# A decoder's second cross attention: three wide-query chunks for four, exponentials read from the PSUM bank, rotary additions on GpSimd

## What was changed

The self-paired chunk is computed once, as the third; its sine product is made by two multiplications over 64 partitions, each reading the other half of the bank. Three chunks a head rotate over four banks. GpSimd makes all three additions. VectorE writes the negated maximum only; ScalarE reads the scores' bank directly, in eight exponentials of 64 elements with that maximum as bias, each with its sum accumulated, so the subtraction and the sum on VectorE go. Bank 7 and `e_sm` are released by other semaphores accordingly, and the weights and tables are laid out anew.

```diff
-        W_Q, W_KCQ, W_QR, W_KR = 0, 1024, 2048, 2432
+        W_Q, W_KCQ, W_QR, W_KR = 0, 1024, 1792, 2176
...
+        def chunk_bank(b, a, c):
+
+            return (2 * QC * b + QC * a + c) % 4
...
             def add(n, a):
-                for c in range(QC - 1):
-                    pool.wait_ge(e_rot, ROT * n + 2 * c + 2)
+                for c in range(QC):
+                    pool.wait_ge(e_rot, ROT * n + (2, 4, ROT)[c])
                     nc.gpsimd.tensor_tensor(e_p[:, a, c, :], e_p[:, a, c, :], e_t2[:, c, :], ALU.add)\
                         .then_inc(e_pd, 1)
...
-                for c in (0, 3, 1, 2):
-                    if above(n, 1) and c in (0, 1):
-                        pe.wait_ge(e_rot, ROT * (n - 1) + (2, 2 * QC)[c])
-                    first = W_KCQ + a * 4 * P + c * P
-                    last = mm3(pe, banks[:, c, :], weights(hp % 2, 0, first, P), weights(hp % 2, 1, first, P),
+                for c in range(QC):
+                    if c == CX and above(n, 2):
+                        pe.wait_ge(e_rot, ROT * (n - 1))
+                    if c == CY and above(n, 1):
+                        pe.wait_ge(e_rot, ROT * (n - 1) + 4)
+                    first = W_KCQ + a * QC * P + c * P
+                    last = mm3(pe, banks[:, chunk_bank(b, a, c), :], weights(hp % 2, 0, first, P), weights(hp % 2, 1, first, P),
                                eq_hi[:, a, :], eq_lo[:, a, :], True, True)
                     last.then_inc(e_big, 1)
...
             def scores(u):
-                pe.wait_ge(e_pd, 2 * (QC - 1) * (u + 1))
-                pe.wait_ge(e_rot, ROT * 2 * (u + 1))
+                pe.wait_ge(e_pd, 2 * QC * (u + 1))
                 pe.wait_ge(e_gd, u + 1)
...
-                    pe.wait_ge(e_cent, u)
+                    pe.wait_ge(e_exp, u)
...
             def exps(u):
                 act.wait_ge(e_cent, u + 1)
-                nc.scalar.activation(e_sm[:, :, :, :], e_sm[:, :, :, :], ACT.Exp).then_inc(e_exp, 1)
+                if not isinstance(u, int) or u:
+                    act.wait_ge(e_back, u)
+                probs = e_sm[:, :, :, :].rearrange("p t a l -> p (t a) l")
+                for g in range(ST * 2):
+                    last = nc.scalar.activation(probs[:, g, :], banks[:, 7, bass.ts(g, LK)], ACT.Exp, bias=sm_max[:, g:g + 1],
+                                                accum_out=sm_sum[:, g:g + 1])
+                last.then_inc(e_exp, 1)
...
-            def rotate(u, a):
+            def rotate(hp, b, a):
+                u = B * hp + b
                 n = 2 * u + a
+                low, high = slice(0, P // 2), slice(P // 2, P)
+                x, y, z = (banks[:, chunk_bank(b, a, c), :] for c in range(QC))
+
+                def cosine(c, chunk):
+                    nc.vector.tensor_tensor(e_p[:, a, c, :], chunk, e_cos[:, c, :], ALU.mult).then_inc(e_rot, 1)
+
+                def sine(c, chunk):
+                    if above(n, 1):
+                        vec.wait_ge(e_pd, QC * (n - 1) + c + 1)
+                    nc.vector.tensor_tensor(e_t2[:, c, :], chunk, e_sin[:, c, :], ALU.mult).then_inc(e_rot, 1)
+
                 if not isinstance(u, int) or u:
                     vec.wait_ge(e_s, u)
-                for c in range(QC):
-                    if c < 2:
-                        vec.wait_ge(e_big, 4 * n + 2 * c + 1)
-                    nc.vector.tensor_tensor(e_p[:, a, c, :], banks[:, c, :], e_cos[:, c, :], ALU.mult).then_inc(e_rot, 1)
...
-                    nc.vector.tensor_tensor(e_t2[:, c, :], banks[:, QC - c, :], e_sin[:, QC - 1 - c, :], ALU.mult)\
-                        .then_inc(e_rot, 1)
-                vec.wait_ge(e_rot, ROT * n + 2 * QC)
-                nc.vector.tensor_tensor(e_p[:, a, QC - 1, :], e_p[:, a, QC - 1, :], e_t2[:, QC - 1, :], ALU.add)\
-                    .then_inc(e_rot, 1)
+                vec.wait_ge(e_big, QC * n + 1)
+                cosine(CX, x)
+                vec.wait_ge(e_big, QC * n + 2)
+                sine(CX, y)
+                cosine(CY, y)
+                sine(CY, x)
+                vec.wait_ge(e_big, QC * n + 3)
+                cosine(CZ, z)
+                if above(n, 1):
+                    vec.wait_ge(e_pd, QC * (n - 1) + CZ + 1)
+                for to, of in ((low, high), (high, low)):
+                    nc.vector.tensor_tensor(e_t2[to, CZ, :], z[of, :], e_sin[of, CZ, :], ALU.mult).then_inc(e_rot, 1)
...
-                step.link(nc.vector.tensor_reduce(top, scores, AX.X, ALU.max))
-                if not isinstance(u, int) or u:
-                    vec.wait_ge(e_back, u)
-                nc.vector.tensor_tensor(probs, scores, top.unsqueeze(2).to_broadcast([P, groups, LK]), ALU.subtract)\
-                    .then_inc(e_cent, 1)
+                nc.vector.tensor_reduce(sm_max[:, 0:groups], scores, AX.X, ALU.max, negate=True).then_inc(e_cent, 1)
...
                 vec.wait_ge(e_exp, u + 1)
-                step.link(nc.vector.tensor_reduce(total, probs, AX.X, ALU.add))
                 step.link(nc.vector.reciprocal(total, total))
```

More of the change, by code:

```diff
@@ L1666, in build @@
         ROT = 2 * QC + 1
+        CX, CY, CZ = range(QC)
         ITEM = 640
-        W_Q, W_KCQ, W_QR, W_KR = 0, 1024, 2048, 2432
+        W_Q, W_KCQ, W_QR, W_KR = 0, 1024, 1792, 2176
         e_raw = [at(f"e_raw{i}", (66, 68.5, 180, 203)[i], [ITEM], F32) for i in range(4)]
@@ L1885, in unit @@
                     elif bank == 7 and b == 2:
-                        pe.wait_ge(e_cent, b - 1)
+                        pe.wait_ge(e_exp, b - 1)
                     tensor_turn(pe, 3, tile, bank, 2)
@@ L2110, in centre @@
                 groups = ST * 2
-                probs = e_sm[:, :, :, :].rearrange("p t a l -> p (t a) l")
                 scores = banks[:, 7, :].rearrange("p (g l) -> p g l", l=LK)
-                top = sm_max[:, 0:groups]
                 vec.wait_ge(e_turn, u + 1)
-                step.link(nc.vector.tensor_reduce(top, scores, AX.X, ALU.max))
-                if not isinstance(u, int) or u:
-                    vec.wait_ge(e_back, u)
-                nc.vector.tensor_tensor(probs, scores, top.unsqueeze(2).to_broadcast([P, groups, LK]), ALU.subtract)\
-                    .then_inc(e_cent, 1)
+                nc.vector.tensor_reduce(sm_max[:, 0:groups], scores, AX.X, ALU.max, negate=True).then_inc(e_cent, 1)
             def scale(u):
@@ L2139, in unit @@
                     scale(u - 2)
-                rotate(u, 0)
+                rotate(hp, b, 0)
                 if later[2]:
@@ L2145, in unit @@
                 vector_item(vec, hp + 1, b)
-                rotate(u, 1)
+                rotate(hp, b, 1)
                 if not later[1]:
@@ L2157, in vector_e @@
                 unit(0, b)
-            with step.loop(1, PAIRS, 3 * B) as hp:
+            with step.loop(1, PAIRS, B) as hp:
                 for b in range(B):
@@ L3016, in layout @@
     q2, q2x = np.r_[128:192, 320:384], np.r_[320:384, 128:192]
-    order, order4 = np.r_[q2, q0, q1], np.r_[q2, q0, q1, q2x]
+    order = np.r_[q0, q1, q2]
     cosq, sinq = rope(S, 384)
-    e_cos, e_sin = (np.ascontiguousarray(t.reshape(3, P, S).transpose(1, 0, 2)) for t in (cosq[order], sinq[np.r_[q1, q0, q2]]))
+    e_cos, e_sin = (np.ascontiguousarray(t.reshape(3, P, S).transpose(1, 0, 2)) for t in (cosq[order], sinq[np.r_[q0, q1, q2x]]))
     ctxE = np.asarray(ctx_512).transpose(2, 0, 1)
@@ L3023, in layout @@
     wq = np.asarray(L1_xattn_Wq).T.reshape(KC, P, pairs, 256).transpose(2, 1, 0, 3).reshape(pairs, P, 1024)
-    wkcq = np.asarray(L1_xattn_w_kc_q)[:, :, order4].reshape(pairs, 2, P, 512).transpose(0, 2, 1, 3).reshape(pairs, P, 1024)
+    wkcq = np.asarray(L1_xattn_w_kc_q)[:, :, order].reshape(pairs, 2, P, 384).transpose(0, 2, 1, 3).reshape(pairs, P, 768)
     wqr = np.asarray(L1_xattn_W_qr)[:, order, :].transpose(0, 2, 1).reshape(pairs, P, 384)
     wkr = np.asarray(L1_xattn_W_kr).reshape(pairs, 2, P, 64).transpose(0, 2, 1, 3).reshape(pairs, P, 128)
-    we1 = np.concatenate([wq, wkcq, wqr, wkr], axis=2).reshape(pairs, P, 4, 640).transpose(0, 2, 1, 3).reshape(32, P, 640)
+    we1 = np.concatenate([wq, wkcq, wqr, wkr, np.zeros((pairs, P, 256), f)], axis=2).reshape(pairs, P, 4, 640).transpose(0, 2, 1, 3).reshape(32, P, 640)
     we2 = np.concatenate([np.asarray(L1_xattn_w_kc_kv), np.asarray(L1_xattn_Wo).T.reshape(HEADS, P, D)], axis=2)
```

## The program it belongs to

```python
q_hk = (hidden_q @ Wq.T).reshape(Bv, Sv, H, K)
q_big = jnp.einsum('bshk,hkq->bshq', q_hk, w_kc_q)            # 384 channels a head
q_big = _apply_rope(q_big, sin_q[None, :, None, :], cos_q[None, :, None, :])
kv_r = _apply_rope(kv_c, sin_k[None], cos_k[None])
q_r = jnp.einsum('bshq,hqr->bhsr', q_big, W_qr)
k_r = jnp.einsum('bld,hdr->bhlr', kv_r, W_kr)
attn = jax.nn.softmax(jnp.einsum('bhsr,bhlr->bhsl', q_r, k_r), axis=-1)
...
def _rotate_half(x):
    half = x.shape[-1] // 2
    return jnp.concatenate([-x[..., half:], x[..., :half]], axis=-1)
def _apply_rope(x, sin, cos):
    return x * cos + _rotate_half(x) * sin
```

## Where the time went without the edit

| | before |
|---|---|
| median of 3 runs | 2155.88 us (2155.64 to 2156.28) |
| the profiled execution | 2152.35 us, span 2150.6 us |
| stretch 1230 to 1690 us, all in this stage | PE busy 451.13, DVE 436.73, POOL 151.38, ACT 129.01 us of 460.00; granted clock 1.00 |
| exponential of a unit (L1978) | 32 in all, mean 622 ns |

### One profiled run, no edit

How to read it: one execution, slowest core, us unless ns; L and a number is a source line. 1 busy time by engine, 2 the same in 40 slices (tenths; PEclk the granted TensorE clock), 3 DMA queues, 4 the chain that set the end, 5 groups by cost and what they waited for, 6 DMA issues and landing times.

```text
span 2150.6 us, 31748 instructions
## 1 busy us (share of the span) xinstructions
PE 1877.8 (87%) x11190; PEld 940.1 (44%) x11190; DVE 1463.8 (68%) x2387; ACT 812.8 (38%) x1249; POOL 627.3 (29%) x434
## 2 busy tenths in 40 slices
PE   7999576659989999689998899999999978999991
PEld 3444343334434444355555444444444434455550
DVE  5567776677885343567575699999999965634453
ACT  3334335452222332355454332222222243254463
POOL 2200000007997002233131033333333301144552
PEclk9999898979999999999999999999999989999996
DMA  7322001212443000020001000000000032333344
GB/s 286 118 78 78 6 8 71 78 64 76 152 172 118 1 1 3 22 70 18 21 18 32 27 19 25 19 24 20 23 24 18 24 111 84 144 117 107 129 148 148
DMA packets 52722, 145.26 MB, mean 68 GB/s; under 512 B 8826, under 2 KB 15738, under 8 KB 48384
## 3 DMA queue, kind: packets, MB, share of 16 engines
q1 hardware_dynamic: 45248, 123.26, 16.6%
q0 software_dynamic: 7360, 20.46, 3.0%
HBM read 108.03 MB, written 33.03 MB: 66 GB/s over the span
## 4 chain that ended last, share of the span: by engine, by line
PE 50%; issue 23%; DVE 14%; POOL 6%; ACT 5%; DMA 1%; POOLq 0%; DVEq 0%; ACTq 0%; SPq 0%
PE banks L119 9%; PE banks L120 9%; PE banks L121 9%; POOL e_p L1773 6%; PE banks L951 4%; PE banks L949 4%; PE banks L1409 3%; PE banks L961 2%; PE banks L963 2%; DVE resid L151 2%; DVE d_nmax L1564 1%; PE banks L1306 1%; DVE ch_lo L1039 1%; DVE bn_raw L140 1%; PE banks L1375 1%
## 5 line engine op out<-in xcount | busy, mean ns | idle before, releaser
L1773 POOL TENSOR_TENSOR e_p<-e_p,e_t 128x512 f32<-128x512 f32 x128 | 161.5, 1273 | 326.9 <-DVE e_t L2098 326.3
L949 PE MATMUL banks<-xT_hi,wc 128*128 128x512 f16 x512 | 195.1, 381 | 2.9 <-DVE c_hid L1034 1.9
L951 PE MATMUL banks<-xT_lo,wc 128*128 128x512 f16 x512 | 195.1, 381 | 0.0
L2090 DVE TENSOR_TENSOR e_p<-banks,e_cos 128x512 f32<-128x512 f32 x192 | 131.2, 683 | 13.7 <-PE banks L121 13.7
L2098 DVE TENSOR_TENSOR e_t<-banks,e_sin 128x512 f32<-128x512 f32 x192 | 131.1, 683 | 0.0
L505 POOL TENSOR_SCALAR raw<-raw 128x2048 f32<-128x2048 f32 (+2 forms) x8 | 26.8, 3350 | 316.8 <-DMA raw<-wd 279.1
L1564 DVE TENSOR_REDUCE d_nmax<-banks 128x1 f32<-128x384 f32 (+1 forms) x192 | 88.6, 502 | 42.2 <-PE banks L1377 42.1
L1034 DVE SCALAR_TENSOR_TENSOR c_hid<-banks,tern,c_silu 128x512 f32<-128x512 f32 x64 | 47.8, 746 | 98.3 <-PE banks L951 94.7
L1039 DVE TENSOR_TENSOR ch_lo<-c_hid,ch_hi 128x512 f16<-128x512 f32 x64 | 83.1, 1299 | 43.8 <-ACT ch_hi L1005 43.8
L1504 ACT ACTIVATE d_prob<-banks 128x512 f32<-128x512 f32 x160 | 93.8, 602 | 42.5 <-PE banks L1391 40.6
L1970 ACT ACTIVATE eq_hi<-banks 128x512 f16<-128x512 f32 x64 | 38.1, 597 | 174.8 <-PE banks L121 174.8
(11 more groups left out here) (387 smaller groups left out, 5052.9 us busy)
## 6 DMA issues: line engine op xcount, KB each, us to landing
raw<-wc SPq DMA_DIRECT2D x24, 1024.0 KB, 4.8
e_raw<-we SPq DMA_DIRECT2D x48, 320.0 KB, 2.9
p_raw<-wf SPq DMA_DIRECT2D x16, 768.0 KB, 5.6
wsplit<-p_cut SPq DMA_DIRECT2D x16, 768.0 KB, 4.0
f_w<-wsplit SPq DMA_DIRECT2D x16, 768.0 KB, 7.3
f_back<-ybuf SPq DMA_DIRECT2D x6, 1024.0 KB, 9.2
xT_raw<-xT SPq DMA_DIRECT2D x4, 1024.0 KB
wa_raw<-wa SPq DMA_DIRECT2D x4, 1024.0 KB, 10.5
```

The lines of the kernel that those rows point to most:

```text
L949: nc.tensor.matmul(banks[:, w, :], wc[:, KC * w + k, bass.ts(e, P)], xT_hi[:, k, bass.ts(b, S)], start=k == 0, stop=False)
L951: last = nc.tensor.matmul(banks[:, w, :], wc[:, KC * w + k, bass.ts(e, P)], xT_lo[:, k, bass.ts(b, S)], start=False, stop=k == KC - 1)
L1773: nc.gpsimd.tensor_tensor(e_p[:, a, c, :], e_p[:, a, c, :], e_t2[:, c, :], ALU.add)\
L2090: nc.vector.tensor_tensor(e_p[:, a, c, :], banks[:, c, :], e_cos[:, c, :], ALU.mult).then_inc(e_rot, 1)
```

## A guess before measuring

VectorE and TensorE were taken to bind together in a ring: +0.3 us a unit net, 10 us in 32 units, plus about 2 us where the last softmax runs exposed, gave 2167 us, range 2143 to 2183.

## Timing with the edit

The kernel now needs 3.0% more time.

The changed kernel takes 2221.3 us (median of 4 runs, 2217.05 to 2224.99) for 2155.76 us before (4 runs): the ratio is 1.0304, with a 95% interval of 1.0285 to 1.0324. It is 65 us slower, 2.0 us for each of the 32 units. The profiled execution took 2224.99 us, with a span of 2223.2 us.

The account below looks back on a forecast made before the run.

Parts of the forecast that it names:

- the two terms that made the forecast slower: On the ring: last addition moved to GpSimd, and eight small exponentials; together they lengthen it by 0.5 to 0.7 us.
- GpSimd's third addition: Last addition moved from VectorE to GpSimd, 1.27 us for 0.70 us; the scores still wait for it.
- the eight exponentials: ScalarE's softmax, 0.245 and 0.189 us each with accumulator read: about 3 to 3.5 us; VectorE's normalisation waits for it.
- the ring: Second cross attention's 32 units: VectorE rotation, TensorE scores, next wide-query chunk, next unit's rotation; VectorE and TensorE bind together.
- TensorE's six saved matmuls a unit: TensorE in each unit: it loses six matmuls; no time of their own was given.
- the scores at 2.7 us: TensorE on the ring, after the last addition: 2.7 us of scores, then 0.9 us to the first rotation.
- VectorE's part of the ring: VectorE's share of the ring in each unit, claimed to shorten by some 0.3 us.
- the two additions that leave the ring: VectorE, per unit: two additions of 0.70 us each taken off.
- the two half-height multiplications that come onto it: VectorE, per unit: two added, each priced at a full one's 0.69 us, as width and not partitions should set it.
- the 1.4 us a unit that the prediction saved on VectorE: VectorE, per unit: additions, subtraction and sum off, two half-height multiplications added; about 1.4 us saved, 43 us over the stage.
- the subtraction and the sum: VectorE's softmax work, per unit: 0.69 us and 0.68 us taken off.
- where the prediction had 0.3 us: Net of the ring's shorter VectorE part and longer GpSimd and exponential parts: +0.3 us a unit, 10 us in 32.

## Review

### Why the prediction was wrong

The direction was right and the size was not: 2167 us were forecast, 11 us over before, with 2143 to 2183 us as the range, and 2221.3 us came. The direction was partly luck: the two terms that made the forecast slower, GpSimd's third addition and the eight exponentials, cost nothing in the kernel that left the chunk whole, with 2154.8 us.

**The main cause.** The chunk that is computed once and read by halves is enough for the whole loss, and without it there is none. With that part alone the kernel took 2218.0 us; with the two other parts and without it, 2154.8 us, a ratio of 0.9996 (0.9985 to 1.0007) to before; with all, 2221.3 us. The loss comes in two ways, which a kernel with useless matmuls in TensorE's wait parts from each other: about 30 us of the 65 are a lower TensorE clock, and about 35 us a longer way round the ring, in which VectorE rotates both heads, the last addition is made, TensorE computes the scores and the next wide-query chunk, and VectorE starts again.

**The clock was not in the sum.** The prediction took TensorE's six saved matmuls a unit as a small gain and the scores at 2.7 us. But the saved matmuls let TensorE's query work end earlier, while the addition that the scores need came later; so TensorE stood still for 2.7 us ahead of the scores, a time in which it had worked before. An estimate from the timelines: six matmuls, 0.215 us from start to start, and 1.55 us more for a unit at full clock are 2.84 us, about that wait. In 17 of the 21 units with such a wait the scores took 4.2 to 5.4 us, at a granted clock of 0.50 to 0.63 in the stretches read, for 2.79 us at 1.00: 1.2 GHz for all or part of them. When 12 useless matmuls filled the wait, each group of scores took 2.79 or 2.80 us, the scores' busy time fell from 121.9 to 91.2 us, and the kernel from 2221.3 to 2191.4 us. The Trainium skill, "TensorE: Matmul & The Clock Gate", Part 1, says of the clock that "the default state is throttled, and activity releases the throttle"; by that rule, filled idle time should give the speed back, and the trace agrees, with 29.9 us.

**The claim that VectorE's part of the ring gets 0.3 us shorter was wrong.** At the prediction's own prices, the two additions that leave the ring (0.70 us each) and the two half-height multiplications that come onto it (0.69 us each) cancel; so the 0.3 us had no sum of its own. Nearly all of the 1.4 us a unit that the prediction saved on VectorE is the subtraction and the sum, and these lay beside the ring, not on it: they ran while TensorE finished the queries and did the scores. Where both and the third addition were taken from VectorE and the chunk was left whole, VectorE's busy time in 460 us fell from 436.73 to 376.38 us and the time stayed, as TensorE was busy for 454.61 of these 460 us.

VectorE's part got longer by about 0.9 us in a unit outside batch 0. First, the half-height multiplications lasted 689 ns, as priced, but they start further apart: 0.70 us behind the instruction before, where full ones start 0.60 us apart, and the instruction behind the pair too starts 0.74 us after its second half. From the first multiplication to the instruction behind the first rotation it took 4.72 us for 4.47 us, without the addition that had been part of it; and from the first multiplication of the second rotation to its last result 4.51 us, for 4.40 us with the addition. The Trainium skill, "VectorE: DVE Perf Modes", section "Two Vector instructions with no wait between them", says that an instruction whose operands start in another group of 32 partitions than the last ones is held until every earlier VectorE instruction has finished. The trace agrees: at the half-height pair, which reads and writes exchanged halves, the 0.08 us overlap of neighbours is gone. Second, the split of the next weights into two parts now runs beside GpSimd's third addition and holds VectorE for 1.30 us instead of 0.74 us; with that addition back on VectorE the split was 814 ns long for 1361 ns. The Trainium skill, "GPSIMD Engine Reference", section "Specifications", says that GpSimd shares its SBUF interfaces with VectorE and contends with instructions that have two SBUF inputs; the split has two, and the trace agrees with these lengths.

These pieces, 0.25, 0.11 and 0.56 us, are 0.92 us. With the wait filled, another 1.40 us passed from VectorE's last product to the scores, with GpSimd's addition between them; before, 0.78 us passed from VectorE's addition to the scores, in which TensorE still worked on the queries. Together that is 1.54 us, for 1.55 us that the unit is longer, where the prediction had 0.3 us. Into a unit of batch 0 it was 0.23 us longer.

**The addition on GpSimd was sized rightly and mattered little.** It took 1.27 us for 0.70 us, and the scores did wait for it. But with the addition back on VectorE the kernel took 2218.8 us for 2221.3 us: a unit outside batch 0 came out 0.4 us shorter, and one of batch 0, where VectorE's two additions made it late, 0.9 us longer.

**The exponentials were oversized, and not on the path.** The prediction added 0.245 and 0.189 us for each of eight pairs, 3 to 3.5 us; a pair started 0.29 to 0.30 us after the last, as the two overlap, 2.48 us in all. VectorE did wait 1.35 us for them. But then it waited 2.48 us more for TensorE, and with one large exponential, the subtraction and the sum put back the kernel took 2219.5 us. A wait in the trace is not on the path where the same engine then waits again for something that does not hang on it.

What stays open: how the 35 us that are not the clock's divide between the extra multiplications, the held starts and the split was read from timelines, not tried one by one, and the pieces do not simply add up. With the split undisturbed and the softmax as before, the halves alone at full clock took 2192.3 us, as much as the whole change at full clock with 2191.4 us, but in other units: the halves alone made a unit outside batch 0 longer by 1.16 us and one of batch 0 by 1.87 us, the whole change by 1.55 and 0.23 us. With the halves alone VectorE itself is nearly full, with 440.67 us of 460. Why the clock stayed up behind some waits and fell behind others of the same length is not shown either.

### What to carry to other kernels

Before a saving on a busy engine is counted, ask on which side of the ring it lies: 60 us less of VectorE in a 460 us stretch were worth nothing beside a full TensorE, while two half-height multiplications per head in place of one full one, on the ring, left the kernel 37 us longer even at full clock. And work taken from TensorE is no gain where it turns into a wait: look at the granted clock behind each new wait, and price the following matmuls at both levels, here 2.79 and 4.5 us for the same twelve.

### What the runs showed of the hardware that was not expected

- A wait of TensorE of 2.7 us ahead of the scores was followed, in 17 units of 21, by scores of 4.2 to 5.4 us for 2.79 us, with a granted clock of 0.50 to 0.63 in the stretches read, and waits of 2.1 us by scores of 4.2 to 4.5 us in most units. Yet 2.40 us ahead of the key products was followed by 1.00. The length of the wait alone does not tell the two apart.
- A 64x512 multiplication that reads one half of the partitions and writes the other took 689 ns, no less than 680 ns for 128x512, and started 0.70 us behind its neighbour, where full-height ones start 0.60 us apart.
- A VectorE instruction with two SBUF inputs (the split, 128x640) took 815 ns alone. It took 1361 ns on average in the changed kernel, where it starts beside a GpSimd addition, and 1.60 us in the kernel that left the chunk whole. In the one row read of each it ended 0.68 and 0.69 us after that addition's end. GpSimd's addition kept its 1.27 us.
